# Transformer block on 8 cores: the transposes of the probabilities between the second key product's matmuls, queries behind it, weighed values from both ends

## The chip, the cores and the metric

One Trainium2 chip, all 8 of its cores. A core works alone: four share one sequence of the batch, each with a quarter of its queries, and none exchanges data. The metric is the device time of the slowest core in microseconds (us). Engines: PE is TensorE's matmuls and PEld its weight loads, DVE is VectorE, ACT ScalarE, POOL GpSimd, SP SyncE, which here issues DMAs.

## What is computed

Two sequences of 1024 tokens, model width 512, 16 heads of 128, causal; then a feed-forward part with ternary weights, hidden width 1365:

```python
q, k, v = einsum('bsd,hed->bhse', layernorm(x), W_Q), ...K, ...V
pattern = softmax(where(causal, -1e9, einsum('bhse,bhme->bhsm', q, k) / sqrt(128)))
z = einsum('bhsm,bhme->bhse', pattern, v)
x = x + layernorm(einsum('bhse,hde->bsd', z, W_O))
w1q, w3q, w2q = (clip(round(w / mean(|w|)), -1, 1) * mean(|w|) for w in (w1, w3, w2))
x = x + layernorm((silu(xn @ w1q.T) * (xn @ w3q.T)) @ w2q.T)    # xn = layernorm(x)
```

## The kernel before

**Numbers in two parts.** Each operand of a product is kept as a rounded high part and a low rest, and a product is three matmuls (`TERMS`: high by high, high by low, low by high). So each result leaves PSUM twice: ScalarE copies the rounded high part (`result_hi`, L487 to L490), VectorE subtracts it for the low part (`result_lo`, L604 to L611). The weights are split likewise when they have landed: ScalarE rounds (`kqo_hi`, L476; `v_hi`, L483), GpSimd subtracts (`kqo_lo`, L404 to L408; `v_lo`, L410 to L413).

**A head.** A core has 256 queries, two tiles of 128, against 1024 keys, which are computed in two halves. TensorE's order in head h is written out in `steps(h)` (L54 to L74): the scores S of both tiles, the first half of the next head's keys K0, three transposes T of the probabilities (each four 128x128 blocks: first query tile, then the two halves of the second), the next head's queries Q, the second half of its keys K1, the weighed values Z, then two parts of V for the next pair of heads with the two outputs O between. Products share three PSUM banks (`accum`) in turn: `USES` lists the products in TensorE's order, and `take_bank` (L821) waits until the third product before is evacuated. `evacuations(h)` (L77 to L98) is the order in which ScalarE and VectorE take what TensorE has made, in their own queues; S has the maximum on VectorE (L686 to L694) and the exponentials on ScalarE (L533), T a copy (L539) and a subtraction (L700), Z three (L545, L717, L720), O the accumulation into `acc` on VectorE (L746).

**Keys and transposes.** `keys` (L826 to L834) is 12 matmuls of 512 columns: four chunks of the model width times three terms. `transpose_probs` (L882 to L888) waits for the exponentials of its part and makes four blocks. The queries (L836) are 12 matmuls of 256 columns, a part of V (L848) 24 of 256.

**Weighed values.** `weigh_values` (L890 to L913) goes through up to eight key tiles; tile j counts only for queries from 32j on, so its pair of matmuls has 512 and 256 columns for j = 0 and 64 and 32 for j = 7. It waits for the evacuated first two transposes ahead of tile 0 and for the third ahead of tile 4. Head 15 does its two query tiles apart; for the second of them (`("Z", 15, 1)`) tiles 0 to 3 are full width.

**Beside it.** In heads 1 to 5 VectorE sums the absolute ternary weights in the gaps (L642). In heads 7 to 13 it cuts them to -1, 0, 1: 33 pieces, 4, 5, 5, 4, 5, 5, 5 a head, each `is_less` (L650), a wait for it, and L653, which reads the raw weights and `is_less`, both in SBUF. `ROOM` places two of a head's pieces behind Z's evacuation and up to three behind the first V's. ScalarE rounds the weights of head h+2 (`kqo_hi`) behind the third transpose's copy, and in odd heads those of the next pair (`v_hi`) behind K1; GpSimd's parts follow as they come. SP's load of the weights n waits for `kqo_lo` of n-1.

Of the kernel before, what the change touches and what calls it, by code (L numbers as in the profile page):

```python
# [22 lines left out]
P = 128  # L23
BATCH, SEQ, D = 2, 1024, 512
HEADS, E = 16, 128
# [4 lines left out]
C = D // P  # L30
# [16 lines left out]
ABS_FROM, ABS_TO = 1, 6  # L47
MEANS = 6
TERN_FROM, TERN_TO = 7, 14
WARM_UP = 9  # L50
# [3 lines left out]
def steps(h):  # L54

    pair, part = h // 2 + 1, 2 * (h % 2)
    s, o = [("S", h, t) for t in range(QT)], [("O", h, t) for t in range(QT)]
    z, k, q = ("Z", h, 0), [("K", h + 1, half) for half in range(2)], ("Q", h + 1, 0)
    t = [("T", h, n) for n in range(3)]
    if h == HEADS - 1:


        return [s[0], ("Z", h - 1, 0), t[0], s[1], z, ("O", h - 1, 0), o[0], ("O", h - 1, 1), t[1], t[2], ("W", h, 8), ("Z", h, 1), ("X", h, 0), ("W", h, 3),
                o[1]]
    mean = [("M", 0, 0)] if h == MEANS else []  # L70
    ahead = [*s, k[0]] + mean + [*t, q, k[1]]
    if h == HEADS - 2:
        return ahead
    return ahead + [z, ("V", pair, part), o[0], ("V", pair, part + 1), o[1]]  # L74


def evacuations(h, scalar=False):  # L77
# [13 lines left out]
    order = steps(h)  # L91
    first, keys = ("T", h, 0), ("K", h + 1, 0)
    order.remove(first)
    order.insert(order.index(keys), first)
    if h == HEADS - 2:
        order.remove(("K", h + 1, 1))
    more = {"S": lambda op: [("S", h, 2)] if op[2] else []}
    return [x for op in order for x in [op] + more.get(op[0], lambda op: [])(op)]  # L98


USES = list(EARLY) + [op for h in range(HEADS) for op in steps(h) if op[0] in "KQVZOM"]
USE = {op: n for n, op in enumerate(USES)}
# [28 lines left out]
def block_kernel(nc, x, xq, mask_in, wkqo, wv, w1, w3, w2, out):  # L131
    ctx = ExitStack()
    with ctx:
# [136 lines left out]
        def z_bank(op):  # L270

            return bank(op).rearrange("p (b q) -> p b q", b=2)
# [191 lines left out]
        def _(act):  # L464
# [60 lines left out]
            for h in range(HEADS):  # L525
                for op in evacuations(h, scalar=True):
# [9 lines left out]
                    elif op[0] == "T":  # L536
                        n = 3 * h + op[2]
                        act.wait_ge(s_t, n + 1)
                        nc.scalar.activation(t_places(op[2])[0], t_bank(op[2]), ACT.Copy).then_inc(s_t_hi, 1)  # L539
                        if op[2] == 2 and h < HEADS - 1:  # L540
                            kqo_hi(h + 2)
# [5 lines left out]
                    elif op[0] == "X":  # L547
                        x1_hi(0)
                    elif op[0] in "KQV":
                        result_hi(op)  # L550
                        if op[0] == "K" and op[2] == 1 and h % 2 and (h + 3) // 2 < PAIRS:
                            v_hi((h + 3) // 2)
# [252 lines left out]
        def _(pe):  # L805
# [20 lines left out]
            def keys(op):  # L826
# [7 lines left out]
                ins.then_inc(s_acc, 1)  # L834

            def queries(op):  # L836
                head = op[1]
# [52 lines left out]
            def weigh_values(op):  # L890
# [9 lines left out]
                high = pt_high.rearrange("p b (j q) -> p b j q", j=HK)  # L900
                for j in range(key_tiles):
                    if j % HK == 0:

                        pe.wait_ge(s_t_free, 3 * h + (3 if j else 1 if end <= P else 2))

                    first = max(begin, OWN * j)
                    v = v_low[:, pair % 2] if j < HK else v_high
                    p = low[:, :, j, first:end] if j < HK else high[:, :, j - HK, first - P:]
                    col = j % HK * 2 * E + lane * E
                    nc.tensor.matmul(z_bank(op)[:, :, first:end], v[:, 0, col:col + E], p, start=(j == 0), stop=False)  # L910
                    ins = nc.tensor.matmul(z_bank(op)[:, 0, first:end], v[:, 1, col:col + E], p[:, 0], start=False,  # L911
                                           stop=(j == key_tiles - 1))
                ins.then_inc(s_acc, 1)  # L913
# [42 lines left out]
            for h in range(HEADS):  # L956
                for op in steps(h):
                    if op[0] == "S":
                        scores(h, op[2])
                    elif op[0] == "K":  # L960
                        if op[2] == 0:
# [137 lines left out]
```

## Time and profile before

| | |
|---|---|
| median of 3 runs | 383.21 us (382.97 to 383.52) |
| the profiled execution | 382.66 us, span of its slowest core 380.5 us (all: 379.2 to 380.5) |
| PE busy | 365.5 us, 96% of the span, 2273 matmuls |
| PEld busy | 326.6 us, 86% |
| DVE busy | 244.1 us, 64% |
| ACT busy | 157.6 us, 41% |
| POOL busy | 87.2 us, 23% |
| chain that ended last | PE 73%, DVE 20%, ACT 2%, issue 2%, DMA 2% |
| granted TensorE clock | 0.987 to 0.996 of 2.4 GHz, mean of a core |

Busy shares are averages over all stages. The chain of work is followed back from the last instruction: what stands in it set the end, the rest had slack. All rows are of core 4, the slowest. A timeline row gives start and duration in us; a run of like instructions is merged with its count, and the bracket says how long the engine stood idle before and what ended that. Recorded durations of matmuls overlap, so what a matmul costs is read from start to start.

### The profile page before, as it was taken

To read this page: it belongs to the slowest core of one execution; us is meant where nothing else is said; L and a number is where in the kernel's file an instruction comes from. 1 tells how busy PE (TensorE), PEld (TensorE's weight loads), DVE (VectorE), ACT (ScalarE), POOL (GpSimd) and SP (SyncE) were. 2 spreads that over 40 slices of the span, in tenths; PEclk is the share of its full clock that TensorE was granted. 3 is DMA by queue.
4 is the path that set the end of the run, shared out by engine and by line. 5 is a ranking of instruction groups with operands and counts; after the bars stand their busy time and mean duration, and the time that the engine had idled before them with its cause. 6 is when DMAs were issued, how large, how long until landed. Compare 5 with 4: busy or idle time off the path is not lost.

```text
span 380.5 us, 5674 instructions; the slowest of 8 cores (379.2 to 380.5 us)
## 1 busy us (share of the span) xinstructions
PE 365.5 (96%) x2273; PEld 326.6 (86%) x2273; DVE 244.1 (64%) x487; ACT 157.6 (41%) x299; POOL 87.2 (23%) x65
## 2 busy tenths in 40 slices
PE   6899999999999999999999999999999999989994
PEld 5899998989898989898989897899879797868883
DVE  3564446767676765736676769594958777685235
ACT  2574617161626263616252451527161625241420
POOL 2634303220231114030603060304121120012001
PEclk9699999999999999999999999999999999999999
DMA  7749996204020402040203020040202010100001
GB/s 189 225 144 299 296 264 216 83 2 140 0 84 1 140 1 84 0 136 3 83 3 104 37 60 24 5 134 0 84 0 83 3 29 0 41 16 0 2 0 55
DMA packets 5913, 29.19 MB, mean 77 GB/s; under 512 B 640, under 2 KB 640, under 8 KB 5504
## 3 DMA queue, kind: packets, MB, share of 16 engines
q1 hardware_dynamic: 5888, 28.84, 24.8%
q8 instruction: 18, 0.29, 0.4%
q14 instruction: 7, 0.06, 0.0%
HBM read 28.31 MB, written 0.52 MB: 76 GB/s over the span
## 4 chain that ended last, share of the span: by engine, by line
PE 73%; DVE 20%; ACT 2%; issue 2%; DMA 2%; SPq 0%; POOLq 0%; DVEq 0%; POOL 0%
PE accum L831 19%; PE accum L861 16%; PE accum L843 6%; PE accum L910 6%; PE score L878 5%; DVE ternary L653 5%; PE score L1004 4%; DVE is_less L650 4%; PE tp L886 3%; PE accum L925 3%; PE accum L911 3%; DVE acc L746 3%; PE accum L1029 3%; PE score L886 2%; DVE values L611 2%
## 5 line engine op out<-in xcount | busy, mean ns | idle before, releaser
L407 POOL TENSOR_TENSOR w_kqo<-raw_kqo,w_kqo 128x1536 fp32r<-128x1536 f32 (+2 forms) x17 | 56.1, 3303 | 228.1 <-ACT w_kqo L480 228.1
L861 PE MATMUL accum<-w_v,tokens 128*128 128x256 f32 x768 | 101.5, 289 | 3.1 <-DVE tokens L601 3.1
L861 PEld LDWEIGHTS accum<-w_v,tokens 128*128 128x128 f32 x768 | 97.5, 195 | 4.6 <-DVE tokens L601 3.4
L831 PE MATMUL accum<-tokens,w_kqo 128*128 128x512 f32 x384 | 93.1, 391 | 0.5 <-DVE acc L746 0.5
L831 PEld LDWEIGHTS accum<-tokens,w_kqo 128*128 128x128 f32 x384 | 70.7, 188 | 15.4 <-issue 1.3
L533 ACT ACTIVATE probs<-score,small 128x512 f32<-128x512 f32 x48 | 32.7, 684 | 52.8 <-DVE small L686 40.4
L490 ACT ACTIVATE values<-accum 128x512 fp32r<-128x512 f32 x32 | 19.1, 597 | 81.1 <-PE accum L861 81.1
L700 DVE TENSOR_TENSOR pt_low<-tp,pt_low 128x512 fp32r<-128x512 f32 x32 | 21.9, 686 | 33.5 <-ACT pt_low L539 33.5
L611 DVE TENSOR_TENSOR values<-accum,values 128x512 fp32r<-128x512 f32 x32 | 22.0, 687 | 23.6 <-ACT values L490 23.6
L878 PE MATMUL score<-keys,qt 128*128 128x512 f32 x144 | 35.7, 391 | 0.0
L611 DVE TENSOR_TENSOR keys<-accum,keys 128x512 fp32r<-128x512 f32 x32 | 21.8, 681 | 20.3 <-ACT keys L490 20.3
L878 PEld LDWEIGHTS score<-keys,qt 128*128 128x128 f32 x144 | 26.9, 188 | 5.8
L490 ACT ACTIVATE keys<-accum 128x512 fp32r<-128x512 f32 x32 | 19.2, 599 | 21.7 <-PE accum L831 21.7
L843 PE MATMUL accum<-tokens,w_kqo 128*128 128x256 f32 x192 | 26.7, 288 | 0.0
L925 PE MATMUL accum<-w_kqo,zt 128*128 128x512 f32 x93 | 26.7, 395 | 0.0
L653 DVE SCALAR_TENSOR_TENSOR ternary<-ternary_f,small,is_less 128x512 fp32r<-128x512 f32 x33 | 24.8, 752 | 1.2
L480 ACT ACTIVATE w_kqo<-raw_kqo 128x1536 fp32r<-128x1536 f32 (+2 forms) x17 | 24.4, 1437 | 0.0
L843 PEld LDWEIGHTS accum<-tokens,w_kqo 128*128 128x128 f32 x192 | 24.0, 188 | 0.1
L746 DVE SCALAR_TENSOR_TENSOR acc<-accum,small,acc 128x512 f32<-128x512 f32 x30 | 22.3, 743 | 0.2
L642 DVE TENSOR_REDUCE small<-ternary_f 128x1 f32<-128x512 f32 x33 | 21.1, 676 | 0.0
L910 PE MATMUL accum<-pt_low,values 128*128 128x512 f32 (+3 forms) x68 | 20.9, 356 | 0.2 <-DVE pt_low L700 0.2
L886 PE MATMUL tp<-identity,probs 128*128 128x128 f32 x128 | 18.2, 276 | 3.0 <-ACT probs L533 2.9
(109 smaller groups left out, 480.9 us busy)
## 6 DMA issues: line engine op xcount, KB each, us to landing
raw_kqo<-wkqo SPq DMA_DIRECT2D x15, 768.0 KB, 5.2
ternary_f<-w SPq DMA_DIRECT2D x3, 2816.0 KB, 16.5
raw_v<-wv SPq DMA_DIRECT2D x8, 512.0 KB, 6.7
ternary_f<-x SPq DMA_DIRECT2D x8, 256.0 KB, 7.6
raw_kqo<-wkqo SPq DMA_DIRECT2D x1, 512.0 KB, 9.9
keys_f<-xq SPq DMA_DIRECT2D x1, 512.0 KB, 4.2
out<-values_f SPq DMA_DIRECT2D x2, 256.0 KB, 2.0
mask<-mask_in SPq DMA_DIRECT2D x1, 256.0 KB, 9.9
```

The source lines that it names most:

```text
L407: nc.gpsimd.tensor_tensor(w_kqo[:, n % 2, 1, first:last], raw_kqo[:, first:last], f32(w_kqo[:, n % 2, 0, first:last]), ALU.subtract).then_ ...
L490: nc.scalar.activation(hi, src, ACT.Copy, scale=SCALE if op[0] == "Q" else 1.0).then_inc(s_acc_hi, 1)
L611: nc.vector.tensor_tensor(lo, src, f32(hi), ALU.subtract).then_inc(s_acc_free, 1)
L653: nc.vector.scalar_tensor_tensor(tern[:, k, :], raw_tern[:, k, :], above[:, w:w + 1], is_less[:, k % 2, :], ALU.is_gt, ALU.subtract).then_ ...
L746: nc.vector.scalar_tensor_tensor(acc[:, t, :], bank(op)[:, :], rinv[:, r:r + 1], acc[:, t, :], ALU.mult, ALU.add).then_inc(s_acc_free, 1)
L831: ins = nc.tensor.matmul(bank(op)[:, :], w_kqo[:, head % 2, a, c * E:(c + 1) * E], xnt[:, b, c, half_of(half)], start=(c == 0 and n == 0), ...
L843: ins = nc.tensor.matmul(dst, w_kqo[:, head % 2, a, D + c * E:D + (c + 1) * E], own[:, b, c, :, 0:OWN], start=(c == 0 and n == 0), stop=(c ...
L861: ins = nc.tensor.matmul(bank(op)[:, k * 2 * E:(k + 1) * 2 * E], xnt[:, a, c, q_tile(2 * part + k)], w_v[:, pair % 2, b, c * 2 * E:(c + 1) ...
L878: ins = nc.tensor.matmul(score[tile + half][:, :], qt[:, a, q_tile(tile)], kt[:, b, half_of(half)], start=(n == 0), stop=(n == 2))
L886: ins = nc.tensor.transpose(tbank[part][:, j * P:(j + 1) * P], probs[:, part * HALF + j * P:part * HALF + (j + 1) * P], identity[:, :])
L910: nc.tensor.matmul(z_bank(op)[:, :, first:end], v[:, 0, col:col + E], p, start=(j == 0), stop=False)
L925: ins = nc.tensor.matmul(bank(op)[:, :], z_place(op)[:, a, q_tile(t)], w_kqo[:, (h + 1) % 2, b, 2 * D:3 * D], start=(n == 0), stop=(n == 2))
```

## The change

The first and second halves of the next head's keys now both stand behind the scores. The second is a new step `KT`: its twelve matmuls with the twelve transposes of the probabilities between them, by the counts of `AFTER`. The queries come behind it. Head 14 keeps its order, and head 15 its own. The evacuations follow: K0, the three T, K1, Q. ScalarE's `kqo_hi(h+2)` moves from behind the third transpose to behind the queries (heads 0 to 13; in head 14 it stays), and `v_hi` of odd heads from behind K1 to behind the last part of V. `weigh_values` takes the key tiles from both ends by turns (0, 7, 1, 6, ...), in all heads, and its wait for all three transposes stands ahead of the first tile.

```diff
--- before.py
+++ after.py
@@ -46,6 +46,7 @@
 XBANKS = 5
 ABS_FROM, ABS_TO = 1, 6
 MEANS = 6
+AFTER = (1, 1, 1, 2, 1, 1, 1, 2, 1, 1, 0, 0)
 TERN_FROM, TERN_TO = 7, 14
 WARM_UP = 9
 EARLY = (("V", 0, 0), ("V", 0, 1), ("K", 0, 0), ("V", 0, 2), ("K", 0, 1), ("Q", 0, 0), ("V", 0, 3))
@@ -68,10 +69,10 @@
         return [s[0], ("Z", h - 1, 0), t[0], s[1], z, ("O", h - 1, 0), o[0], ("O", h - 1, 1), t[1], t[2], ("W", h, 8), ("Z", h, 1), ("X", h, 0), ("W", h, 3),
                 o[1]]
     mean = [("M", 0, 0)] if h == MEANS else []
-    ahead = [*s, k[0]] + mean + [*t, q, k[1]]
     if h == HEADS - 2:
-        return ahead
-    return ahead + [z, ("V", pair, part), o[0], ("V", pair, part + 1), o[1]]
+        return [*s, k[0]] + mean + [*t, q, k[1]]
+
+    return [*s, k[0]] + mean + [("KT", h + 1, 1), q] + [z, ("V", pair, part), o[0], ("V", pair, part + 1), o[1]]
 
 
 def evacuations(h, scalar=False):
@@ -89,16 +90,20 @@
             order = [s[0], keys, ("Z", before, 0), t[0], s[1], z[0], s[2]]
         return order + [("O", before, 0), o[0], ("O", before, 1), t[1], t[2], z[1], ("X", h, 0), o[1]]
     order = steps(h)
-    first, keys = ("T", h, 0), ("K", h + 1, 0)
-    order.remove(first)
-    order.insert(order.index(keys), first)
     if h == HEADS - 2:
+        first, keys = ("T", h, 0), ("K", h + 1, 0)
+        order.remove(first)
+        order.insert(order.index(keys), first)
         order.remove(("K", h + 1, 1))
+    else:
+        n = order.index(("KT", h + 1, 1))
+        order[n:n + 1] = [("T", h, 0), ("T", h, 1), ("T", h, 2), ("K", h + 1, 1)]
     more = {"S": lambda op: [("S", h, 2)] if op[2] else []}
     return [x for op in order for x in [op] + more.get(op[0], lambda op: [])(op)]
 
 
-USES = list(EARLY) + [op for h in range(HEADS) for op in steps(h) if op[0] in "KQVZOM"]
+USES = list(EARLY) + [("K",) + op[1:] if op[0] == "KT" else op for h in range(HEADS) for op in steps(h)
+                      if op[0] == "KT" or op[0] in "KQVZOM"]
 USE = {op: n for n, op in enumerate(USES)}
 FREED = {op: n for n, op in enumerate([*EARLY] + [op for h in range(HEADS) for op in evacuations(h) if op in USE])}
 SPLIT = {op: n for n, op in enumerate([*EARLY] + [op for h in range(HEADS) for op in evacuations(h) if op[0] in "KQV"])}
@@ -537,7 +542,7 @@
                         n = 3 * h + op[2]
                         act.wait_ge(s_t, n + 1)
                         nc.scalar.activation(t_places(op[2])[0], t_bank(op[2]), ACT.Copy).then_inc(s_t_hi, 1)
-                        if op[2] == 2 and h < HEADS - 1:
+                        if op[2] == 2 and h == HEADS - 2:
                             kqo_hi(h + 2)
                     elif op[0] == "Z":
 
@@ -548,7 +553,9 @@
                         x1_hi(0)
                     elif op[0] in "KQV":
                         result_hi(op)
-                        if op[0] == "K" and op[2] == 1 and h % 2 and (h + 3) // 2 < PAIRS:
+                        if op[0] == "Q" and h < HEADS - 2:
+                            kqo_hi(h + 2)
+                        if op[0] == "V" and op[2] == 3 and (h + 3) // 2 < PAIRS:
                             v_hi((h + 3) // 2)
 
             def silu(i):
@@ -833,6 +840,29 @@
                                                stop=(c == C - 1 and n == 2))
                 ins.then_inc(s_acc, 1)
 
+            def keys_and_transposes(op, h):
+
+                head, half = op[1], op[2]
+                take_bank(("K", head, half))
+                m = block = 0
+                for c in range(C):
+                    for n, (a, b) in enumerate(TERMS):
+                        keys_done = nc.tensor.matmul(bank(("K", head, half))[:, :], w_kqo[:, head % 2, a, c * E:(c + 1) * E],
+                                                     xnt[:, b, c, half_of(half)], start=(c == 0 and n == 0),
+                                                     stop=(c == C - 1 and n == 2))
+                        for _ in range(AFTER[m]):
+                            part, j = block // HK, block % HK
+                            if j == 0:
+                                pe.wait_ge(s_exp, 3 * h + part + 1)
+                            ins = nc.tensor.transpose(tbank[part][:, j * P:(j + 1) * P],
+                                                      probs[:, part * HALF + j * P:part * HALF + (j + 1) * P],
+                                                      identity[:, :])
+                            if j == HK - 1:
+                                ins.then_inc(s_t, 1)
+                            block += 1
+                        m += 1
+                keys_done.then_inc(s_acc, 1)
+
             def queries(op):
                 head = op[1]
                 take_bank(op)
@@ -898,18 +928,17 @@
                 key_tiles = end // OWN
                 low = pt_low.rearrange("p b (j q) -> p b j q", j=HK)
                 high = pt_high.rearrange("p b (j q) -> p b j q", j=HK)
-                for j in range(key_tiles):
-                    if j % HK == 0:
-
-                        pe.wait_ge(s_t_free, 3 * h + (3 if j else 1 if end <= P else 2))
-
+
+                order = [j for n in range(key_tiles // 2) for j in (n, key_tiles - 1 - n)]
+                pe.wait_ge(s_t_free, 3 * h + (1 if end <= P else 3))
+                for j in order:
                     first = max(begin, OWN * j)
                     v = v_low[:, pair % 2] if j < HK else v_high
                     p = low[:, :, j, first:end] if j < HK else high[:, :, j - HK, first - P:]
                     col = j % HK * 2 * E + lane * E
-                    nc.tensor.matmul(z_bank(op)[:, :, first:end], v[:, 0, col:col + E], p, start=(j == 0), stop=False)
+                    nc.tensor.matmul(z_bank(op)[:, :, first:end], v[:, 0, col:col + E], p, start=(j == order[0]), stop=False)
                     ins = nc.tensor.matmul(z_bank(op)[:, 0, first:end], v[:, 1, col:col + E], p[:, 0], start=False,
-                                           stop=(j == key_tiles - 1))
+                                           stop=(j == order[-1]))
                 ins.then_inc(s_acc, 1)
 
             def output(op):
@@ -957,6 +986,8 @@
                 for op in steps(h):
                     if op[0] == "S":
                         scores(h, op[2])
+                    elif op[0] == "KT":
+                        keys_and_transposes(op, h)
                     elif op[0] == "K":
                         if op[2] == 0:
```

## Rows read from the trace of the kernel before

**Rows 1.** The chain of work, in order of time: start us, us, what
```profile
95.79 2.73 PE accum L831 x12
98.52 0.88 PE tp L886 x8
99.83 1.42 PE accum L843 x12
101.25 2.73 PE accum L831 x12
106.00 2.97 PE accum L861 x24
...
115.28 2.73 PE accum L831 x12
...
173.98 2.73 PE accum L831 x12
```

**Rows 2.** Timeline of PE, heads 13 and 14: start us, us, instruction [idle before <-releaser]
```profile
306.80 3.12 PE L861 MATMUL accum<-w_v,tokens 128*128 128x256 f32 x24
...
313.32 0.86 PE L925 MATMUL accum<-w_kqo,zt 128*128 128x512 f32 x3
...
316.07 2.89 PE L831 MATMUL accum<-tokens,w_kqo 128*128 128x512 f32 x12
...
319.79 0.66 PE L886 MATMUL tp<-identity,probs 128*128 128x128 f32 x4 [0.39 <-ACT probs L533]
```

**Rows 3.** Timeline of DVE in head 13, two cuts and the accumulation
```profile
308.20 0.48 DVE L650 TENSOR_SCALAR is_less<-ternary_f,small 128x512 f32<-128x512 f32 x1
...
309.38 0.48 DVE L650 TENSOR_SCALAR is_less<-ternary_f,small 128x512 f32<-128x512 f32 x1
...
314.75 0.75 DVE L746 SCALAR_TENSOR_TENSOR acc<-accum,small,acc 128x512 f32<-128x512 f32 x1
```

**Rows 4.** Timeline of PE, head 3, from keys to transposes
```profile
98.12 0.40 PE L831 MATMUL accum<-tokens,w_kqo 128*128 128x512 f32 x1
98.36 0.28 PE L886 MATMUL tp<-identity,probs 128*128 128x128 f32 x1
```

**Rows 5.** Timeline of PE's weight loads among the weighed values, head 3
```profile
104.77 0.19 PEld L911 LDWEIGHTS accum<-pt_low,values 128*128 128x128 f32 x1
104.93 0.19 PEld L910 LDWEIGHTS accum<-pt_high,values 128*128 128x128 f32 x1
105.04 0.19 PEld L911 LDWEIGHTS accum<-pt_high,values 128*128 128x128 f32 x1
```

**Rows 6.** Timeline of ACT, heads 11 and 13
```profile
263.92 1.05 ACT L485 ACTIVATE w_v<-raw_v 128x1024 fp32r<-128x1024 f32 x1
...
301.85 1.53 ACT L480 ACTIVATE w_kqo<-raw_kqo 128x1536 fp32r<-128x1536 f32 x1
303.22 0.42 ACT L490 ACTIVATE qt<-accum 128x256 fp32r<-128x256 f32 x1
...
313.52 0.60 ACT L490 ACTIVATE values<-accum 128x512 fp32r<-128x512 f32 x1 [2.97 <-PE accum L861]
```

**Rows 7.** Timeline of POOL, heads 9, 13 and 14
```profile
224.52 2.43 POOL L412 TENSOR_TENSOR w_v<-raw_v,w_v 128x1024 fp32r<-128x1024 f32 x1
...
303.45 3.49 POOL L407 TENSOR_TENSOR w_kqo<-raw_kqo,w_kqo 128x1536 fp32r<-128x1536 f32 x1 [16.87 <-ACT w_kqo L480]
322.94 1.29 POOL L407 TENSOR_TENSOR w_kqo<-raw_kqo,w_kqo 128x512 fp32r<-128x512 f32 x1 [16.00 <-ACT w_kqo L480]
```

**Rows 8.** Timeline of DVE, heads 9 and 14
```profile
225.83 1.39 DVE L650 TENSOR_SCALAR is_less<-ternary_f,small 128x512 f32<-128x512 f32 x1
...
323.38 0.87 DVE L708 TENSOR_TENSOR small<-small 128x1 f32<-128x1 f32 x1
```

**Rows 9.** Timeline of PE, the last weighed values and what follows
```profile
338.74 0.38 PE L910 MATMUL accum<-pt_high,values 128*128 128x256 f32 x1 [0.98 <-DVE pt_high L700]
...
339.73 0.66 PE L934 MATMUL tp<-identity,values_f 128*128 128x128 f32 x4
```

## The prediction, made before the changed kernel was run

> **What bounds the kernel now.** I read the chain of work in order of time first. Away from the ternary heads the whole head is TensorE: one head takes 115.28 - 95.79 = 19.49 us, and inside it a key product is 12 matmuls in 2.73, the twelve transposes run from 98.52 to 99.83 (1.31, 0.109 each), the queries take 1.42, and the weighed values fill 103.98 to 106.00, about 2.03 [rows 1]. So in heads 0 to 6 whatever the change adds to TensorE is added to the time.
>
> Heads 7 to 13 are different. From the key product of head 7 (173.98, [rows 1]) to that of head 14 (316.07, [rows 2]) there are 142.1 us, 20.3 a head. In those heads VectorE cuts the ternary weights (4, 5, 5, 4, 5, 5, 5 pieces, a piece being L650 and L653), and it is never idle between the first cut (308.20) and the running maximum of the scores. The transposes of the second block start only at 319.79, after an idle stretch that the exponentials ended [rows 2]. That is a loop over the engines: first cut, remaining evacuations, scores, exponentials, transposes, products, weighed values, next first cut. Its VectorE part, from first cut to second transposes, is 319.79 - 308.20 = 11.59 with five pieces; a piece is 309.38 - 308.20 = 1.18 [rows 2, 3].
>
> **The matmuls themselves.** A K matmul ahead of a transpose starts it 0.24 later, against 2.73/12 = 0.227 between its like [rows 1, 4]. The first transposes and the matmul behind one may lose a little more; both are near the rounding. I take 0.013 for each switch back and forth. There are ten in `AFTER` for one before, so 9 x 0.013 = 0.12 a head; bounds are 0 and 0.02 a switch (0.18 a head). Does alternation give something back? In the weighed values wide and narrow already take turns: the weight load behind the tile of 320 columns comes 0.16 after the one before it, the one behind the tile of 160 columns 0.11 later [rows 5]. So each matmul costs the larger of its own stream and the 0.11 of the next load, and a wide neighbour pays for nothing. Order then changes nothing: I cost the new order of the eight tiles at 0. The Trainium skill (TensorE: Matmul & The Clock Gate, What happens when you issue a matmul) says that TensorE's queue pulls weight loads ahead of matmuls in flight. Taken as more than one load ahead, that is the third rival below.
>
> **What the new order takes off.** The second block of transposes is now due after four more K matmuls, so the wait at 319.79 is covered. From there to the end of Q were the transposes, Q, and then K1 ahead of Z; now eight K matmuls (1.82) and eight transposes (0.87) with switches (0.09) make 2.78, then Q 1.42. If nothing else moved, first cut to first cut would be 11.59 + 2.78 + 1.42 + 2.03 (Z) + 1.40 (306.80 to 308.20) = 19.2, under TensorE's own 19.49 + 0.12 = 19.61 [rows 1 to 3].
>
> **What moves with it.** `kqo_hi(h+2)`, the rounding of the next weights on ScalarE, goes from behind the third transpose to behind Q, and GpSimd's `kqo_lo` follows it. ScalarE takes a finished product 0.20 after its end (V ends at 313.32, copy at 313.52); the copy of Q is 0.42 of which some 0.1 overlaps; the rounding is 1.53 and GpSimd starts 0.07 behind it (301.85 + 1.53, then 303.45), for 3.49 [rows 2, 6, 7]. So `kqo_lo` now runs from Q's end + 2.1 to Q's end + 5.6. The first cut becomes ready at Q's end + 2.03 + 1.40 = + 3.43, in its middle. Before, it came after `kqo_lo` (303.45 + 3.49 = 306.94, cut at 308.20) [rows 3, 7].
>
> What happens when a cut meets a GpSimd subtraction is in the trace: the L650 at 225.83 took 1.39 for its usual 0.48 and ended at 227.22, with the GpSimd subtraction (224.52 + 2.43 = 226.95) [rows 3, 7, 8]. It behaves as if it had started 0.2 ahead of GpSimd's end. The 128x1 addition L708 did the same at 323.38: 0.87, until GpSimd was done at 324.23 [rows 7, 8]. By the Trainium skill (SBUF — State Buffer, Who interferes with whom) a two-port VectorE instruction and one with two SBUF inputs exclude a GpSimd reader for its whole length, and the first to start wins. The trace agrees on that order of events.
>
> So in each ternary head the first free cut is at Q's end + 5.4. **The loop** is 11.59 + 2.78 + 1.42 + 5.41 = 21.2 with five pieces, 20.0 with four. There is a second hold. `v_hi` moves behind the last V of an odd head, so its GpSimd part comes later too. That V ends 313.32 - 306.80 = 6.52 behind Z, at Q's end + 8.55, which is 3.14 behind the first cut; its copy starts 0.2 later and takes 0.5 with the overlap, `v_hi` takes 1.05 and GpSimd starts 0.07 behind it: `v_lo` wants to start 4.96 behind the first cut [rows 2, 6]. VectorE is then in the cuts, which with five pieces last until 314.75 - 308.20 = 6.55 [rows 3]. No row shows GpSimd arriving second. Its cost is 0 if VectorE keeps the port until the last cut, and 2.25 (`v_lo`'s 2.43 less the 0.2) if GpSimd gets in between two of them. L653 waits for its L650 on a semaphore, so the port is let go there; the nearest rows are the two holds above, so I take 2.25, and 0 for the low end. It falls in heads 9 and 11 (odd, five pieces, a V pair to come); in head 7 the last of four pieces has begun by then.
>
> **Sum.** From head 7's key product to its first cut: 2.73 + 4.16 + 1.42 + 5.41 = 13.7. First cut of 7 to that of 13: 20.0 + 21.2 + (21.2 + 2.25) + 20.0 + (21.2 + 2.25) + 21.2 = 129.3. To head 14's key product, behind the accumulation at 6.55 that takes 0.75 and some 0.1 to be seen: 7.4. Together 150.5 for 142.1: + 8.4. In head 14, whose order stays, the second transposes now come 11.59 - 7.4 = 4.2 behind the key product instead of 3.72: + 0.5 [rows 2, 3]. Heads 0 to 6: 7 x 0.12 = + 0.8; there the DVE work is reductions and no cut.
> At the end, the second tile of head 15 ran its four low tiles before the wait that ended at 338.74; the new wait stands ahead of all eight. Those are eight matmuls at 0.11 or a little more, some 0.85, and the transposes of x1 (339.73) and all of the FFN stand behind them [rows 5, 9]: + 0.85. In the other heads that wait costs nothing: the third block is finished 0.45 before K1's end and Z is due 1.42 after it, 1.9 against about 1.55 for 0.2 to ScalarE, the copy and the subtraction. No DMA is added; `kqo_lo` ends at Q's end + 5.6, the key product that reads it starts at Q's end + 2.03 + 9.27 (306.80 to 316.07, [rows 2]), and SP's next load, which waits for `kqo_lo`, moves with its use. The new places in the evacuations (K0 ahead of T0, K1 ahead of Q) and in the turn of the three banks cost nothing: each evacuation is over at least one product ahead of the next use of its bank.
> Sum: + 10.5. The profiled execution took 382.66 (span 380.5); that gives 393.2. The median shown is 383.21, 0.55 more: 393.7 in its terms.
>
> **Rivals.** First: VectorE keeps the port in heads 9 and 11. Everything else as above, 4.5 less: 389.2. For it: back-to-back instructions of VectorE overlap; against it: the semaphore between L650 and L653. Between 387.3 (switches free) and 389.9.
> Second, the other sign: the cut is not held by `kqo_lo`, because a hold needs the port at the start of the cut or because `kqo_lo` is done by then. The point from which it decides is Q's end + 3.4: a `kqo_lo` over by then costs nothing. Then every head is TensorE's 19.61, 137.3 for 142.1: - 4.8, + 0.8 + 0.85 = - 3.1, 380.1. Against it stands the hold at 225.83 and that the arithmetic misses the point by 2.2.
> Third: loads do run more than one ahead, and alternation pays in Z as its name says. Four matmuls of a wide and a narrow tile would cost the four loads, 0.44, so Z 1.76 for 2.03: 15 x 0.27 = 4.0 less than the sum, 389.7. The load starts speak against it [rows 5].
>
> **Numbers.** The sum as it stands 0.48, first rival 0.28, second 0.11, third 0.06, something else 0.07 (of it 0.03 near no change, 0.04 slower). About 0.2% is what a measurement of this kernel tells from no change. Faster 0.11, same 0.03, slower 0.86. The range runs from the first rival's low end to the sum with dear switches and a 2.5 us hold: 387.0 to 395.5.
>
> **What would show it.** Head periods near 19.6 in heads 0 to 6, 21 and more from 8 on. L650's first execution in each of heads 7 to 13 near 2.5 us, ending with GpSimd's L407, and no idle time at the transposes but in head 14. L650 or L653 of 2.7 in heads 9 and 11, or none (first rival). Z still 2.0 us; the wait of the last Z 0.85 longer. If L650 stays at 0.48 throughout, the prediction is wrong in sign.

## The result, and the profile of the changed kernel

The changed kernel takes 397.4 us where the kernel before takes 383.1 (medians of ten runs each, on the same chips); the ratio is 1.0366, with a 95% interval of 1.0354 to 1.0378. In two of the ten runs of each kernel some cores ran at a lower clock throughout and the time was longer; the ratio is taken without them. Slower was forecast, at 393.7 us; the result lies above the forecast range, which ended at 395.5. The page of the profile of the changed kernel, core 3 (the engines' share of the span, then the chain that ended last, by engine):

```profile
span 393.9 us, 5674 instructions; the slowest of 8 cores (391.4 to 393.9 us)
...
PE 370.5 (94%) x2273; PEld 327.6 (83%) x2273; DVE 260.1 (66%) x487; ACT 160.6 (41%) x299; POOL 88.2 (22%) x65
...
PE 78%; DVE 17%; DMA 2%; issue 2%; ACT 1%; SPq 0%; POOLq 0%; DVEq 0%; POOL 0%
```

The span grew from 380.5 to 393.9 us with the same 2273 matmuls. VectorE is busy 16 us longer with the same 487 instructions: it counts as busy while it is held. Where the 13.4 us lie is told best by the start of K0 in each head, read from the trace of each kernel (us from the first weight load of one K0 to that of the next; "forecast" is worked out from the prediction's loop; the before column is the median of the eight cores, as is after unless two values stand):

| from K0 to the next K0, in head | before | forecast | after |
|---|---|---|---|
| 3 | 19.49 | 19.61 | 19.55 |
| 7 | 19.5 | 19.9 | 20.0 |
| 8 | 20.0 | 21.2 | 21.1 |
| 9 | 21.0 | 23.5 | 23.2 |
| 10 | 20.6 | 20.0 | 21.5; 19.9 on cores 1 and 5 |
| 11 | 20.2 | 23.5 | 23.2 |
| 12 | 20.6 | 21.2 | 22.6 |
| 13 | 20.4 | 21.2 | 21.1 |
| K0 of head 14 to the first FFN product | 25.96 | 27.3 | 28.55 |
| from there to the end | 38.7 | 38.7 | 38.6 |

Seven rows are as forecast within 0.3 us, and three are not: heads 10 and 12, and the tail. In the plain heads the chain of work shows the key product at this distance (start us, us, what), for 19.49 [rows 1]:

```profile
95.80 2.72 PE accum L838 x12
...
115.35 2.72 PE accum L838 x12
```

**The two holds.** VectorE in head 9 of the changed kernel, from the first cut to the accumulation, answers to [rows 3, 8]:

```profile
226.88 2.34 DVE L657 TENSOR_SCALAR is_less<-ternary_f,small 128x512 f32<-128x512 f32 x1
229.25 0.75 DVE L660 SCALAR_TENSOR_TENSOR ternary<-ternary_f,small,is_less 128x512 fp32r<-128x512 f32 x1
...
233.40 0.75 DVE L660 SCALAR_TENSOR_TENSOR ternary<-ternary_f,small,is_less 128x512 fp32r<-128x512 f32 x1
234.07 2.58 DVE L657 TENSOR_SCALAR is_less<-ternary_f,small 128x512 f32<-128x512 f32 x1
236.69 0.75 DVE L660 SCALAR_TENSOR_TENSOR ternary<-ternary_f,small,is_less 128x512 fp32r<-128x512 f32 x1
237.36 0.75 DVE L753 SCALAR_TENSOR_TENSOR acc<-accum,small,acc 128x512 f32<-128x512 f32 x1
```

and GpSimd in the same stretch to [rows 7]:

```profile
225.43 3.50 POOL L412 TENSOR_TENSOR w_kqo<-raw_kqo,w_kqo 128x1536 fp32r<-128x1536 f32 x1 [17.61 <-ACT w_kqo L485]
233.77 2.60 POOL L417 TENSOR_TENSOR w_v<-raw_v,w_v 128x1024 fp32r<-128x1024 f32 x1 [4.84 <-ACT w_v L490]
```

The first cut (226.88) takes 2.34 for 0.48: it waits for `kqo_lo`, which ends at 228.93. GpSimd's second subtraction starts at 233.77, while VectorE is in L660 of the fourth piece. The fifth piece's L657 then takes 2.58 and ends at 236.65, behind `v_lo` (233.77 + 2.60 = 236.37). Over all eight cores 72 of the 264 cuts are held, nine on each core: the first of each head from 7 to 13, and one more in heads 9 and 11.

**TensorE behind them.** PE around K0 of heads 10 and 14 (and the second transposes of head 14):

```profile
232.70 2.20 PE L908 MATMUL score<-keys,qt 128*128 128x512 f32 x9
238.25 4.57 PE L838 MATMUL accum<-tokens,w_kqo 128*128 128x512 f32 x12 [3.35 <-DVE acc L753]
...
326.82 3.01 PE L838 MATMUL accum<-tokens,w_kqo 128*128 128x512 f32 x12 [1.19 <-DVE acc L753]
...
330.97 0.66 PE L916 MATMUL tp<-identity,probs 128*128 128x128 f32 x4 [0.70 <-ACT probs L538]
```

K0 of head 10 stands idle for `acc` (L753 of the row above) and then takes 4.57. In head 14, behind a shorter idle time, it has its usual pace: its row has 3.01 (the 2.73 of the rows before is read from start to start, without the overlap of the last matmul). The windows show the granted clock (PEclk) ahead of K0 of heads 10 and 12 and in it:

```profile
core 3: us, PE busy (x) PEld busy (x) DVE busy (x) ACT busy (x) POOL busy (x), PEclk, DMA share, GB/s
233.50:238.20 4.70, 1.41 (x7) 0.83 (x5) 4.67 (x5) 0.19 (x1) 2.60 (x1) 1.00 0.02 5
238.20:242.60 4.40, 4.35 (x12) 3.49 (x13) 3.18 (x7) 1.82 (x5) 0.00 (x0) 0.61 0.00 0
278.00:283.00 5.00, 1.67 (x8) 1.07 (x7) 4.93 (x6) 0.43 (x1) 2.62 (x1) 1.00 0.02 6
283.00:286.90 3.90, 3.90 (x10) 3.09 (x11) 3.14 (x7) 1.36 (x3) 0.00 (x0) 0.56 0.00 0
```

So TensorE ran at the full 2.4 GHz before, and behind an idle stretch of 3.9 us (start of one weight load to the next; 3.35 of it without a matmul in flight) it was granted 0.61 and 0.56 of it on average, that is 1.2 GHz for most of the stretch read. On core 1 the same idle stretch of head 10 was followed by the full clock:

```profile
233.50:238.20 4.70, 1.37 (x7) 0.84 (x6) 4.66 (x5) 0.00 (x0) 2.01 (x1) 1.00 0.00 0
238.20:241.20 3.00, 3.00 (x17) 2.41 (x15) 2.32 (x6) 1.28 (x3) 0.00 (x0) 1.00 0.02 5
```

which is why its head 10 took 19.9 us. In head 12 all eight cores slowed.

**The tail.** The last Z, with what is ahead and behind, answers to [rows 9]:

```profile
346.02 2.08 PE L1013 MATMUL score<-ternary 128*128 128x512 f32 x8
350.11 0.36 PE L939 MATMUL accum<-pt_low,values 128*128 128x256 f32 x1 [2.00 <-DVE pt_high L707]
...
352.40 1.07 PE L963 MATMUL tp<-identity,values_f 128*128 128x128 f32 x4
353.13 1.63 PE L1013 MATMUL score<-ternary 128*128 128x512 f32 x3
...
355.38 0.84 PE L1035 MATMUL score<-ternary,tokens 128*128 128x512 f32 x3
```

The eight tiles now all stand behind the wait that ended at 350.11, where four of them had run before it [rows 9]. Behind Z the three matmuls of L1013 start 0.43 us and more apart, where the eight ahead of the wait start 0.23 apart, and the windows give the clock:

```profile
346.00:350.10 4.10, 2.10 (x11) 1.44 (x10) 3.96 (x10) 0.83 (x2) 1.36 (x4) 1.00 0.00 0
352.40:355.40 3.00, 3.00 (x13) 2.59 (x13) 1.27 (x3) 2.15 (x3) 0.00 (x0) 0.60 0.00 0
```

### The profile page after: what moved, and what is told of

Its sections match the earlier page's. It is cut to its first block, busy times and chain, and to the rows that moved or that the text cites. A ratio compares the mean times of both kernels' runs of the same rounds, so it can differ in the third digit from the quotient of the medians.

```text
span 393.9 us, 5674 instructions; the slowest of 8 cores (391.4 to 393.9 us)
## 1 busy us (share of the span) xinstructions
PE 370.5 (94%) x2273; PEld 327.6 (83%) x2273; DVE 260.1 (66%) x487; ACT 160.6 (41%) x299; POOL 88.2 (22%) x65
## 3 DMA queue, kind: packets, MB, share of 16 engines
q1 hardware_dynamic: 5888, 28.84, 22.5%
## 4 chain that ended last, share of the span: by engine, by line
PE 78%; DVE 17%; DMA 2%; issue 2%; ACT 1%; SPq 0%; POOLq 0%; DVEq 0%; POOL 0%
PE accum L891 17%; PE accum L838 13%; PE accum L850 10%; DVE is_less L657 6%; PE accum L939 6%; PE accum L873 6%; PE score L908 5%; DVE ternary L660 4%; PE score L1035 4%; PE accum L954 3%; PE tp L857 3%; PE accum L940 3%; PE accum L1060 3%; DVE acc L753 2%; DMA raw_v<-wv 2%; PE score L857 2%
## 5 line engine op out<-in xcount | busy, mean ns | idle before, releaser
L838 PE MATMUL accum<-tokens,w_kqo 128*128 128x512 f32 x216 | 56.0, 411 | 10.4 <-DVE acc L753 10.3
L838 PEld LDWEIGHTS accum<-tokens,w_kqo 128*128 128x128 f32 x216 | 42.1, 198 | 22.0 <-issue 13.1
L850 PE MATMUL accum<-tokens,w_kqo 128*128 128x512 f32 x168 | 59.9, 464 | 0.0
L850 PEld LDWEIGHTS accum<-tokens,w_kqo 128*128 128x128 f32 x168 | 30.6, 189 | 8.5
L657 DVE TENSOR_SCALAR is_less<-ternary_f,small 128x512 f32<-128x512 f32 x33 | 33.1, 1003 | 0.0
L939 PE MATMUL accum<-pt_low,values 128*128 128x512 f32 (+3 forms) x68 | 27.3, 405 | 2.2 <-DVE pt_high L707 2.0
L857 PE MATMUL tp<-identity,probs 128*128 128x128 f32 x112 | 28.1, 271 | 0.0
L954 PE MATMUL accum<-w_kqo,zt 128*128 128x512 f32 x93 | 27.3, 401 | 0.0
L873 PEld LDWEIGHTS accum<-tokens,w_kqo 128*128 128x128 f32 x192 | 24.9, 188 | 1.2
L660 DVE SCALAR_TENSOR_TENSOR ternary<-ternary_f,small,is_less 128x512 fp32r<-128x512 f32 x33 | 24.8, 751 | 1.2
L873 PE MATMUL accum<-tokens,w_kqo 128*128 128x256 f32 x192 | 25.4, 281 | 0.0
L417 POOL TENSOR_TENSOR w_v<-raw_v,w_v 128x1024 fp32r<-128x1024 f32 x7 | 17.5, 2499 | 34.1 <-ACT w_v L490 34.1
```

The source lines that it names most:

```text
L657: nc.vector.tensor_scalar(is_less[:, k % 2, :], raw_tern[:, k, :], below[:, w:w + 1], None, ALU.is_lt).then_inc(s_less, 1)
L660: nc.vector.scalar_tensor_tensor(tern[:, k, :], raw_tern[:, k, :], above[:, w:w + 1], is_less[:, k % 2, :], ALU.is_gt, ALU.subtract).then_ ...
L838: ins = nc.tensor.matmul(bank(op)[:, :], w_kqo[:, head % 2, a, c * E:(c + 1) * E], xnt[:, b, c, half_of(half)], start=(c == 0 and n == 0), ...
L850: keys_done = nc.tensor.matmul(bank(("K", head, half))[:, :], w_kqo[:, head % 2, a, c * E:(c + 1) * E], xnt[:, b, c, half_of(half)], start ...
L857: ins = nc.tensor.transpose(tbank[part][:, j * P:(j + 1) * P], probs[:, part * HALF + j * P:part * HALF + (j + 1) * P], identity[:, :])
L873: ins = nc.tensor.matmul(dst, w_kqo[:, head % 2, a, D + c * E:D + (c + 1) * E], own[:, b, c, :, 0:OWN], start=(c == 0 and n == 0), stop=(c ...
```

## The experiments

Every run is beside the kernel before on its chip. Times are medians. On the chip of experiments 5, 6, 10 (first run) and 11, where the kernel before took 386.3, heads 0 and 1 were longer in every kernel profiled (the granted clock was 0.81 in parts of them), so there the ratio is the thing to read.

**1. `kqo_hi` back behind the third transpose.** Edit of the changed kernel:

```diff
-                        if op[2] == 2 and h == HEADS - 2:
+                        if op[2] == 2 and h < HEADS - 1:
                             kqo_hi(h + 2)
...
-                        if op[0] == "Q" and h < HEADS - 2:
-                            kqo_hi(h + 2)
```

> The changed kernel with kqo_hi behind the third transpose again, as it was before; v_hi stays at the end of odd heads. Theory (holds): GpSimd's kqo_lo then ends at Q's end + 3.9 instead of + 5.6, the first cut waits 0.3 us instead of 2.0, heads 7 to 13 are bound by TensorE at 19.6 us, v_lo comes after the last cut so the second hold goes too, and with the 3.9 us gaps the half clock of heads 10 and 12. From the key product of head 7 to that of head 14 about 137 us instead of 152.5; in all 380 to 382.5 us. Rival (the new order of TensorE itself is dear in heads with cuts): those heads stay above 20.5 us and the kernel above 388 us.

381.7 us for 382.7, ratio 0.997 (0.996 to 0.999). Every head from 7 to 13 takes 19.55 us on every core: 136.8 us for 152.7. L655, the first line of a cut there, over all its 33 executions (line, count, busy us, mean ns):

```profile
L655 DVE TENSOR_SCALAR is_less<-ternary_f,small 128x512 f32<-128x512 f32 x33 | 17.2, 520 | 0.0
```

0.52 on average: the first cut of each head takes 0.67 for 0.48, so holds of 0.2 us are there (0.3 were expected), and they are hidden. Two lines of ScalarE's order make the difference between 397 and 382. The tail did not get better: 27.1 us on three cores, 28.5 on two and 29.7 to 30.0 on three.

**2. GpSimd's subtraction cut short, order untouched.** Edit:

```diff
                 pool.wait_ge(s_kqo_hi, n + 1)
+                if 9 <= n < HEADS:
+                    first, last = 0, 8
```

> The changed kernel, with the GpSimd subtraction for the weights of heads 9 to 15 cut to 8 of its 1536 columns; the low parts of those weights are left out. Order and waits stay as in the change. Theory: no cut is held by it, L650's counterpart stays at 0.48 in all heads, and v_lo wants the port only behind the last cut; heads 7 to 13 at 19.6 us, 380 to 382.5 us in all, as with kqo_hi put back. Rival (the lateness of kqo_hi on ScalarE or the order of products costs, not the port): no change from 397 us.

381.0 us for 382.7, ratio 0.994 (0.992 to 0.997); heads 7 to 13 at 19.55. No cut is held:

```profile
L659 DVE TENSOR_SCALAR is_less<-ternary_f,small 128x512 f32<-128x512 f32 x33 | 15.8, 479 | 0.0
```

Here ScalarE rounds as late as in the change. Its lateness costs nothing by itself; what costs is GpSimd in the port when the cut comes.

**3. `v_lo` cut short in heads 9 and 11.** Edit:

```diff
                 pool.wait_ge(s_v_hi, pair)
-                nc.gpsimd.tensor_tensor(w_v[:, pair % 2, 1, :], raw_v[:, :], f32(w_v[:, pair % 2, 0, :]), ALU.subtract
+                c = slice(0, 8 if pair >= 6 else C * 2 * E)
+                nc.gpsimd.tensor_tensor(w_v[:, pair % 2, 1, c], raw_v[:, c], f32(w_v[:, pair % 2, 0, c]), ALU.subtract
```

> The changed kernel, with the GpSimd subtraction for the values' weights of the pairs 6 and 7 (made in heads 9 and 11) cut to 8 of its 1024 columns; the rest of those low parts is left out. Theory: the second hold of 2.1 us in heads 9 and 11 goes, the idle time ahead of K0 in heads 10 and 12 falls from 3.9 to 1.8 us, and the granted clock of those heads stays full: 2 x 2.1 + 1.5 + 1.3 = 7.0 us less than the change, about 390 us. If the clock has another cause than the long gap: 4.2 us less, about 393 us.

389.5 us for 382.7, ratio 1.016 (1.013 to 1.020). Heads 9 to 12 take 21.1, 19.95, 21.1 and 21.1 us on all cores: the second hold is gone from 9 and 11, and the surplus of 10 and 12 with it. Idle stretches of 1.8 us were never followed by a lower clock.

**4. TensorE kept busy ahead of K0.** Edit:

```diff
                             pe.wait_ge(s_kqo, h + 2)
+                            if h in (10, 12):
+                                for _ in range(14):
+                                    nc.tensor.matmul(tp[0][:, :], xnt[:, 0, 0, 0:P], xnt[:, 0, 0, 0:HALF], start=True, stop=True)
                         keys(op)
```

> The changed kernel, with 14 extra matmuls of 512 columns (3.2 us, into a transpose bank that is free then) ahead of K0 in heads 10 and 12, where TensorE stands idle for 3.9 us. They add no work to the chain if they fit the gap. Theory (the half clock follows from the idle time): the key products of heads 10 and 12 run at 0.227 us a matmul, the period from K0 of head 10 to that of 11 falls from 21.5 to 20.0 and of head 12 to 13 from 22.5 to 21.2: 2.8 us less than the change, about 394.5 us. Rival (the slow matmuls have another cause, a port or a late operand): no gain, 397 us or more.

394.1 us for 382.7, ratio 1.029 (1.026 to 1.031). PE around K0 of head 10 on core 3, and the same windows as above:

```profile
232.31 2.21 PE L908 MATMUL score<-keys,qt 128*128 128x512 f32 x9
234.36 3.33 PE L997 MATMUL tp<-tokens 128*128 128x512 f32 x14
237.80 3.03 PE L838 MATMUL accum<-tokens,w_kqo 128*128 128x512 f32 x12
```

```profile
233.50:238.20 4.70, 4.60 (x21) 3.51 (x20) 4.67 (x5) 0.00 (x0) 2.52 (x1) 1.00 0.00 0
238.20:242.60 4.40, 4.40 (x24) 3.45 (x23) 2.83 (x7) 2.17 (x7) 0.00 (x0) 1.00 0.00 0
278.00:283.00 5.00, 4.88 (x22) 3.69 (x21) 4.96 (x8) 0.09 (x1) 1.23 (x1) 1.00 0.00 0
283.00:286.90 3.90, 3.90 (x24) 3.08 (x22) 1.75 (x4) 3.17 (x9) 0.00 (x0) 1.00 0.00 0
```

The extra matmuls fill the gap, K0 waits as long as before, and then takes 3.03 by its row where it took 4.57. The granted clock is 1.00 in all four stretches. The cuts are held as in the change. This is what parts the half clock from the holds: adding work where TensorE stood idle makes the kernel 3.3 us shorter (3.0 by the two ratios, 2.8 in heads 7 to 13 of the traces).

**5. Only the weighed values changed.** `weigh_values` of the change in the kernel before, nothing else.

> The kernel before with only weigh_values changed (tiles from both ends, one wait for all three transposes ahead of them). Theory: the eight tiles cost 2.03 to 2.07 us as before, since each matmul costs the larger of its stream and the next load; the last Z of head 15 starts only behind its wait, so from K0 of head 14 to the first up product 25.96 us become 26.8, and 28.2 to 29.6 on cores whose clock is halved after the longer idle time. The slowest core decides: 385 to 387 us for 382.9. Rival (a narrow tile behind a wide one hides its load): Z at 1.76 us, 15 x 0.27 = 4 us less, at most 382 us.

389.1 us for 386.3, ratio 1.006 (1.004 to 1.009). Heads 3 to 5 take 19.48 to 19.53 us, so alternating wide and narrow tiles costs and gives nothing. The tail takes 26.93 us on two cores, 28.34 on four and 29.7 to 29.9 on two. The wait costs 0.97 by itself, and where the clock fell, 1.4 or 2.9 more. The rival with hidden loads falls.

**6. The change with the former weighed values.** The reverse of 5.

> The changed kernel with the former weigh_values (tiles in order, waits ahead of tile 0 and tile 4). Theory: the part from K0 of head 14 to the first up product falls from 28.5 to about 26.4 us, and each head loses the few hundredths by which the new Z is longer; 2.3 to 3 us less than the change, 394 to 395 us. The holds and the half clock in heads 10 and 12 stay. Heads 1 to 6 tell what the ten switches between key matmuls and transposes cost: 19.49 us if nothing, 19.61 us as predicted.

398.0 us for 386.3, ratio 1.030 (1.028 to 1.032). The tail takes 26.2 us on all cores, with no core slowed. Heads 3 to 5 still take 19.55, so that the 0.06 over 19.49 is put down to the ten switches of keys and transposes (with the roundings alone moved, experiments 8 and 9, they take 19.49). Heads 10 and 12 keep the holds and the half clock, head 10 on five cores and head 12 on all; one core took 23.95 in head 12.

**7. TensorE kept busy ahead of the last Z.** Experiment 1 with:

```diff
-        return [s[0], ("Z", h - 1, 0), t[0], s[1], z, ("O", h - 1, 0), o[0], ("O", h - 1, 1), t[1], t[2], ("W", h, 8), ("Z", h, 1), ("X", h, 0), ("W", h, 3),
+        return [s[0], ("Z", h - 1, 0), t[0], s[1], z, ("O", h - 1, 0), o[0], ("O", h - 1, 1), t[1], t[2], ("W", h, 18), ("Z", h, 1), ("X", h, 0), ("W", h, 3),
```

> x1_kqo_back with 18 instead of 8 idle-time matmuls of 512 columns ahead of the last Z, where TensorE stands idle for some 2.6 us. Theory (the half clock of the last stage follows from that idle time): from K0 of head 14 to the first up product 27.1 us on all cores, where x1_kqo_back had 27.1, 28.5 or 29.9 us; 379 us for its 381.7. Rival (the spread has another cause): the spread stays and the time too.

379.0 us for 383.0, ratio 0.991 (0.989 to 0.994). The tail takes 27.17 us on every core. The windows of the idle stretch, now filled, and of what follows Z:

```profile
330.00:334.20 4.20, 4.20 (x21) 3.42 (x20) 4.06 (x10) 0.84 (x2) 1.45 (x4) 1.00 0.00 0
336.00:338.00 2.00, 2.00 (x12) 1.40 (x11) 1.27 (x3) 1.61 (x3) 0.00 (x0) 1.00 0.00 0
```

**8. Only the rounding moved.** The kernel before with:

```diff
-                        if op[2] == 2 and h < HEADS - 1:
+                        if op[2] == 2 and h == HEADS - 2:
                             kqo_hi(h + 2)
...
-                        if op[0] == "K" and op[2] == 1 and h % 2 and (h + 3) // 2 < PAIRS:
+                        if op[0] == "K" and op[2] == 1 and h < HEADS - 2:
+                            kqo_hi(h + 2)
+                        if op[0] == "V" and op[2] == 3 and (h + 3) // 2 < PAIRS:
                             v_hi((h + 3) // 2)
```

> The kernel before, its order of products and its Z untouched; only kqo_hi moves behind K1 and v_hi behind the last V, so that GpSimd starts as late as in the change. Theory: the first cut waits for kqo_lo in each of heads 7 to 13 (2.3 us in L650), and GpSimd gets in between two cuts in heads 9 and 11; the loop is 11.59 + 5.02 + 5.5 = 22.1 us with five pieces, 20.9 with four, 24.4 with the second hold: 14 us more from head 7 to head 14, and 3 us of half clock in heads 10 and 12; about 400 us, more than the change itself. If the new order of products made the change slow, this one is near 383 us.

400.6 us for 383.0, ratio 1.047 (1.045 to 1.049): with TensorE's order untouched it is slower than the change. Heads 8 and 13 take 22.5 us and heads 9 and 11 24.6, for the 22.1 and 24.4 of the expectation. The granted clock fell to half on all cores in head 10 and on four of the eight in head 12. Both holds are there, VectorE and GpSimd in head 9:

```profile
229.17 2.60 DVE L652 TENSOR_SCALAR is_less<-ternary_f,small 128x512 f32<-128x512 f32 x1
...
235.95 0.75 DVE L655 SCALAR_TENSOR_TENSOR ternary<-ternary_f,small,is_less 128x512 fp32r<-128x512 f32 x1
236.62 2.58 DVE L652 TENSOR_SCALAR is_less<-ternary_f,small 128x512 f32<-128x512 f32 x1
239.24 0.75 DVE L655 SCALAR_TENSOR_TENSOR ternary<-ternary_f,small,is_less 128x512 fp32r<-128x512 f32 x1
```

```profile
227.98 3.51 POOL L407 TENSOR_TENSOR w_kqo<-raw_kqo,w_kqo 128x1536 fp32r<-128x1536 f32 x1 [18.99 <-ACT w_kqo L480]
236.10 2.82 POOL L412 TENSOR_TENSOR w_v<-raw_v,w_v 128x1024 fp32r<-128x1024 f32 x1 [4.62 <-ACT w_v L485]
```

Again GpSimd arrives (236.10) in the middle of the two-input L655 and has the port before the next cut.

**9. Only `v_hi` moved.** The kernel before with `v_hi` behind the last V of odd heads.

> The kernel before with v_hi alone behind the last V of odd heads. Theory: v_lo no longer runs when the first cut of heads 7, 9 and 11 is ready, so the holds of 0.9 us (L650 at 1.39) go; it comes 6.9 us behind the first cut, after the last one at 6.55. 1.8 to 2.6 us less than before, 380.5 to 381.3 us for 383.1. If GpSimd still meets a cut: no change or slower.

380.3 us for 383.0, ratio 0.993 (0.992 to 0.995). No cut is held, where the one of [rows 8] was:

```profile
L650 DVE TENSOR_SCALAR is_less<-ternary_f,small 128x512 f32<-128x512 f32 x33 | 15.8, 479 | 0.0
```

So the same move that costs 2.1 us twice in the change is a gain of 2.7 us alone: there the first cut is not late, and `v_lo` arrives behind the last one.

**10. What is left of the change.** The order of products and the moved `v_hi`, with `kqo_hi` put back (experiment 1) and the former weighed values:

> The change's order of products, with kqo_hi behind the third transpose and the former weigh_values; v_hi at the end of odd heads. Theory: heads 1 to 14 at 19.5 us each with no cut held by more than 0.3 us, and the tail of the kernel before (25.96 to 26.4 us from K0 of head 14 to the first up product, no half clock there): 5 us less than before in heads 7 to 13, 377.5 to 378.5 us for 382.9. Rival (the tail's length comes from the new order of the heads, not from Z's wait): 380 us or more.

381.4 us for 386.3, ratio 0.987 (0.985 to 0.989). Heads 2 to 13 take 19.55 to 19.6 us but for head 6 with its extra product (19.8), the tail 26.2. Again, on another chip:

> b2_kt_old_z once more, beside the kernel before on the chip of this call: 0.9872 of it, as measured, or 378.2 us for 383.1.

378.2 us for 383.0, ratio 0.988 (0.986 to 0.990). This version beats both kernels. The moved `v_hi` alone had 380.3 on this chip (experiment 9), so 2.7 of the 4.8 us are its and 2.1 come from the order of the products.

**11. GpSimd well ahead of the cuts.** As experiment 10, with the roundings moved (EARLY_FROM is 7):

```diff
                                                  ).then_inc(s_exp, 1)
+                        if t == 0 and EARLY_FROM <= h < HEADS - 2:
+                            kqo_hi(h + 2)
...
-                        if op[2] == 2 and h < HEADS - 1:
+                        if op[2] == 2 and (h < EARLY_FROM or h == HEADS - 2):
                             kqo_hi(h + 2)
...
-                        if op[0] == "V" and op[2] == 3 and (h + 3) // 2 < PAIRS:
+                        if op[0] == "K" and op[2] == 0 and h % 2 and (h + 3) // 2 < PAIRS:
                             v_hi((h + 3) // 2)
```

> As b2_kt_old_z, but from head 7 on kqo_hi stands behind the first exponential and v_hi behind K0's copy, so that GpSimd is done some 3 us ahead of the first cut. Theory: no cut held at all (L650's counterpart at 0.48 in all 33), but the second exponentials are 0.5 us later where VectorE is late; the loop of five-piece heads is then 19.5 to 19.8 us. Equal to b2_kt_old_z within 0.5 us, or up to 1.3 us above. If the holds still cost something in b2_kt_old_z, this one is faster.

381.7 us for 386.3, ratio 0.988 (0.986 to 0.990), the same as experiment 10. No cut is held at all, but heads 9, 10, 12 and 13 take 19.76 us; which wait makes that was not followed up. The tail is 25.97 instead of 26.2. A hold of 0.2 us that other work hides is worth no more than that.

## Why the prediction was right on the holds and wrong in its sum

- **The holds of the first cut** were as forecast: 2.34 us in L657 for "near 2.5", in each of heads 7 to 13, ending with `kqo_lo`. Experiments 1, 2 and 8 show the cause from three sides.
- **The second hold** was taken at 2.25 and measured 2.1 (2.58 less 0.48). The place argued for it was the wait between L650 and L653 of a piece. The trace shows another: the port passed from L660, which has two SBUF inputs, to GpSimd, and the next piece's L657 was held (experiment 3 takes this hold away with `v_lo`). Whether GpSimd would also get in at the wait between L657 and L660 no run shows, since it never arrived there. The forecast arrival, 4.96 us behind the first cut's effective start, is 233.77 - 228.74 = 5.03.
- **The loop** of 21.2, 20.0 and 23.45 us gave heads 7, 8, 9, 11 and 13 within 0.25 us. The first rival (VectorE keeps the port) and the second (no hold, 380.1 us) fell.
- **The failed step is the sum itself: it had no term for TensorE's clock behind an idle stretch.** The key product of heads 10 and 12 was to start behind the accumulation and then to take its usual 2.73. Its row took up to 4.57, where a free one has 2.9 to 3.0 ([rows 2], experiment 4). The idle stretch could be read off the sum: K0 due at 7.4 + 2.25 behind the first cut, TensorE there much earlier. What TensorE would do after it was not asked. The lower clock costs 1.5 us in head 10, on the cores where it fell, and 1.4 in head 12 (with it heads 7 to 13 add up to 152.7, in experiment 4 to 149.9), and in the tail 1.4 (28.55, and 27.17 in experiment 7): 4.2 us unrounded.
- **With that term the sum closes for the profiled executions.** Without the clock, heads 7 to 13 take 149.9 for the 150.5 forecast, of it 0.3 in the two second holds. Heads 0 to 6 grew by 0.35 together for 0.84, and the tail by 1.2 for 1.35. So the forecast 10.5 becomes 10.5 - 0.6 - 0.5 - 0.15 + 4.2 = 13.45, for the 13.4 measured from 380.5 to 393.9.
- **Another 0.85 us of the miss is open.** The median of the ten runs, 397.4, lies 1.4 above the profiled execution's 396.0, where the forecast carried 0.55 from the kernel before. In five of the ten the slowest core has a mean granted clock of 0.973, where the lowest of the profiled execution is 0.976. That would fit a core that lost 2.9 us in the tail in place of 1.4, as some do in experiments 1 and 5; no trace of these runs is kept, so it is not shown.
- **The ends of the range** do not follow from their own terms: free switches take the first rival to about 387.7 (it has 387.3 and 387.0), dear switches and a 2.5 us hold take the sum to about 395.0 (it has 395.5). The measured time lies above either.
- **The switches** of keys and transposes were taken at 0.12 us a head and measured 0.06 (experiment 6).
- **The order of Z's tiles** was taken at 0 and is 0 (experiment 5), so the third rival fell too. **The wait ahead of the last Z** was taken at 0.85 and costs 0.97; the later transposes of head 14 were taken at 0.5 and came 0.43 later (330.97 - 326.82 = 4.15 for 3.72 [rows 2]). Counted from K0's weight load, as in the table, 0.24 of it shows (26.20 in experiment 6 for 25.96), since that load ran 0.2 ahead of its matmul in the kernel before and does not behind an idle stretch.
- **What the new order takes off** was right: without the holds heads 7 to 13 take 19.55 us each, 5.5 us less than before in all (136.8 for 142.3). Of these 2.3 come from the moved `v_hi` (140.0 in experiment 9) and 3.2 from the order of the products.

## What to carry to other kernels

When an instruction moves, follow it through the engines that wait for it to the port it takes, and ask what stands there at the new time: here two lines of ScalarE's order decided 15 us, through GpSimd, VectorE and TensorE. When a sum makes TensorE wait for microseconds in one piece, price what its clock does afterwards too, and read the trace per core, since the slowest one sets the time. A change of several parts can be a gain with one part in the wrong place: take the parts one by one before the whole is dropped.

## What the runs showed of the hardware that was not expected

- Behind idle stretches of 3.9 us the granted clock fell on six of eight cores in head 10 and on all in head 12 of the changed kernel, on five and all in experiment 6, on all and four in experiment 8. Behind 2.6 us, ahead of the last Z, it fell on all cores of the changed kernel and on five, five, seven, four and six of eight in experiments 1 to 5, with two sizes (1.4 and 2.9 us). Behind 1.8 us, and behind the 1.3 us ahead of the last Z in the kernel before, it fell on none. Filled with matmuls whose result nobody reads, the same stretches were followed by the full clock on all cores (experiments 4 and 7). What sets the difference between cores is left open.
- A GpSimd subtraction that arrives while VectorE is in a two-input instruction gets the port at its end, although VectorE's next instruction needs it and is already queued: 2.60 and 2.82 us for 2.40 on GpSimd's side, 2.58 for 0.48 on VectorE's. By the Trainium skill (SBUF — State Buffer, Who interferes with whom) whoever issues first gets the shared pair for the whole instruction; the trace agrees for each instruction by itself, and a row of VectorE's instructions is not one instruction to it.
- The maximum over the scores with the mask (L693, L701; one operand in PSUM, the mask in SBUF) ran beside GpSimd in the changed kernel at its usual 0.69 and 0.76 us, and was never held.
